# Graph network on one core: the node stages' software pipelines as a loop on each engine

## Chip, core and metric

The kernel runs on one core of one Trainium2 chip. The metric is the device time of one execution in microseconds (us). Engine names are those of the profile: PE (matrix engine; PEld is its weight load), DVE (vector), ACT (scalar), POOL (GpSimd) and SP (the engine that issues most transfers); a q behind the name means the engine's sequencer, which reads the instructions and issues them.

## What is computed

Four graph layers over 50,000 nodes of 128 float32 features and 25,000 edges, with a residual and a layer norm after each:

```python
edge_index = jnp.stack([src, dst])
x = _layernorm(x + _L0(x, edge_index, edge_weight, ...))      # two GCN layers, then W_agg
x = _layernorm(x + _L1(x, edge_index, ...))                   # mean of neighbours, relu
x = _layernorm(x + _L2(x, edge_attr_128, edge_index, ...))    # sum of edge features, LN, silu MLP
x = _layernorm(x + _L3(edge_index, edge_type, x, ...))        # two relational layers
# each layer: messages of edges -> segment_sum by target node -> products with weights
agg = jax.ops.segment_sum(msg, dst, num_segments=n)
out = x @ Ws.T + bs + (agg / cnt[:, None]) @ Wn.T + bn + bias
```

## The kernel before

After a front part that sorts the edges on the chip (up to about 372 us of the span), five pairs of stages follow one another: an edge stage, which gathers rows of the source nodes, multiplies them with 0/1 matrices and stores a sum for each node in DRAM, and a node stage, which reads the sums and applies the weights. The edge stages are `l0a`, `l0b`, `l1`, `l3a`, `l3b`; the node stages behind them are `d0`, `d1`, `d2`, `d3a`, `d3b`. This case is about the node stages.

A node stage works on 98 groups (`GROUPS`) of 512 nodes. The work on a group is cut into small stages, each on one engine: a load (SP), transposes and products (PE), copies out of PSUM and activations (ACT), averages, residuals and row statistics (DVE), powers and some element-wise work (POOL), a store (SP). Every engine runs its own list through `pipeline(engine, n, unroll, stages)`. An entry is a stage with its lag: in step t the stage handles group t - lag. The order in the list is the order of issue inside a step, and with n = 98 and `lag_max` the largest lag (after the smallest is taken off) there are n + lag_max steps. `unroll` is 8; `slot` is the group modulo 8 and picks the buffer, `q` is the group divided by 8, and `i` is the group. Semaphores count groups, so a stage waits for `i + 1` of its producer, or for `i - 3` where a buffer of a ring of four must be free; loads wait on a semaphore for each slot, with a value made from `q`. `later(i, behind)` leaves such a wait out for the first groups. `SETTLE` in DVE's lists (in `row_stats`) is a drain: the sequencer stops until DVE is through. DVE's list ends with the row statistics: a drain, `bn_stats` of four rows (L1116), a drain, `bn_aggr` (L1122), for d2, d3a and d3b another drain, then the two moment instructions (L1128, L1129) for each norm.

The waits are written out by the engines' `wait_ge`. DVE's `average` (L1157, output nT) waits for the loaded sums (`in`), for the inverse spread over partitions by PE (`iv`) and for products three groups back (`mm`). In d3a and d3b the statistics wait for `mm` of their own group, `add_beta` for POOL's `scaled` and, in d3b, PE's `shifted`. On PE the products of d0 (L1603 to L1620) wait for `xT`, `nT` and `act`. On SP and POOL, `held` waits and raises a counter in one instruction (L503, L632). SP's transfers take their rows of DRAM from `i`, as `table[bass.ds(i * ROWS, p * K), :]`; loads run eight groups ahead of their use.

Two places already have a loop on the engine, both in the front part: `lows` on DVE (L908 to L912) and `counted` on PE (L1486 to L1491), each with a body of 28 short steps and waits against values made from the loop's index. All of the node stages are written out step by step in Python.

Of the kernel before, what the change touches and what calls it, by code (L numbers as in the profile page):

```python
# [50 lines left out]
IN_RANGE = "the table is built on the chip from counts of tiles and groups, which bound it"  # L51

def pipeline(engine, n, unroll, stages):

    ahead = min(item[1] for item in stages if item)
    stages = [item and (item[0], item[1] - ahead) for item in stages]
    lag_max = max(item[1] for item in stages if item)  # L60

    def step(j, u):
        for item in stages:
            if item is SETTLE:
                engine.drain()  # L65
                continue
            stage, lag = item
            slot = (u - lag) % unroll
            q = j + (u - lag - slot) // unroll
            i = q * unroll + slot  # L70
            if not isinstance(i, int) or 0 <= i < n:
                stage(i, q, slot)

    for t in range(n + lag_max):
        step(t // unroll, t % unroll)

# [5 lines left out]
def program(nc, t, out):  # L83

    ctx = ExitStack()
    with ctx:
# [412 lines left out]
        def _(sp):  # L499
# [57 lines left out]
            def nodes(phase, front, front_free, late, ready, dest, lag):  # L557
# [42 lines left out]
                def store(i, q, slot):  # L600
# [3 lines left out]
                                 xout[0:p, slot % 4, :, :]).then_inc(s[f"st{slot % 4}"].sem, 16)  # L604

                pipeline(sp, GROUPS, 8, [(load, 0)] + [(late_load(*item[:-1]), item[-1]) for item in late] + [(store, lag)])
                stores_done(sp, phase)
                stage_end(sp)
# [19 lines left out]
        def _(pool):  # L628
# [165 lines left out]
            beside("d0", (), lambda: scatter("src", as_turned))  # L794
            edges("l0b", 2)
            beside("d1", ("add", "x2", "root0"), lambda: pipeline(pool, GROUPS, 8, [(add_x, 4), (join, 8), (power("d1", 0, "var", None, False), 12)]))
            edges("l1", 3)
            beside("d2", ("hrs", "rstd", "rstd2"), d2)
            edges("l3a", 4)
            beside("d3a", ("scaled", "rstd"), lambda: pipeline(pool, GROUPS, 8, [(scale("d3a", 0), 8), (power("d3a", 0, "var", "rstd"), 6)]))  # L800
            edges("l3b", 5)
            beside("d3b", ("scaled", "rstd", "rstd2"), lambda: pipeline(pool, GROUPS, 8, [(scale("d3b", 1), 8), (power("d3b", 0, "var", "rstd"), 6),
# [991 lines left out]
```

## Time and profile before

| | us |
|---|---|
| median of 3 runs | 4302.34 |
| lowest, highest | 4301.41, 4302.42 |
| the profiled execution's own time | 4301.41 |
| its span, first to last instruction | 4299.6 |

The profile is of one execution. Its page gives busy times, a chain of the work that ended last, and the transfers; the trace behind it can be asked for one stretch, engine or line. Times in it are from the span's start. "Idle before" is the time that an engine stood still ahead of an instruction, with what ended it; "issue" there means that nothing the profile shows was waited for. Three numbers such as 53/57/71 are the least, median and greatest duration in ns of one instruction. Short instructions on an engine overlap at their ends, so the pace is to be read from starts. The granted clock is TensorE's, as a share of full speed; over the whole span it is 0.943.

### The profile page before, as it was taken

To read this page: it belongs to the slowest core of one execution; us is meant where nothing else is said; L and a number is where in the kernel's file an instruction comes from. 1 tells how busy PE (TensorE), PEld (TensorE's weight loads), DVE (VectorE), ACT (ScalarE), POOL (GpSimd) and SP (SyncE) were. 2 spreads that over 40 slices of the span, in tenths; PEclk is the share of its full clock that TensorE was granted. 3 is DMA by queue.
4 is the path that set the end of the run, shared out by engine and by line. 5 is a ranking of instruction groups with operands and counts; after the bars stand their busy time and mean duration, and the time that the engine had idled before them with its cause. 6 is when DMAs were issued, how large, how long until landed. Compare 5 with 4: busy or idle time off the path is not lost.

```text
span 4299.6 us, 82569 instructions
## 1 busy us (share of the span) xinstructions
PE 3573.2 (83%) x18554; PEld 2238.7 (52%) x18662; DVE 3393.7 (79%) x13347; ACT 2210.1 (51%) x4608; POOL 2943.6 (68%) x3313
## 2 busy tenths in 40 slices
PE   4674999999688999687999999995788774788776
PEld 1221444688234666234899999993334441334443
DVE  8996754466765788644999999998887998879998
ACT  0000367433156888443666666663266661366776
POOL 4764654577776999675666666664775886757887
PEclk6876999999899999899999999997899997999999
DMA  3334567787257887345555555542577883577775
GB/s 87 95 93 66 162 211 242 269 280 248 80 163 241 287 285 259 125 153 183 163 170 169 175 168 175 169 149 70 154 228 243 264 255 106 174 242 248 249 251 193
DMA packets 536158, 811.17 MB, mean 189 GB/s; under 512 B 129246, under 2 KB 184006, under 8 KB 535710
## 3 DMA queue, kind: packets, MB, share of 16 engines
q1 hardware_dynamic: 318844, 532.13, 39.3%
q10 hardware_dynamic: 162769, 169.41, 11.7%
q0 software_dynamic: 54096, 104.47, 9.0%
q8 instruction: 182, 2.98, 0.3%
q14 instruction: 267, 2.18, 0.2%
HBM read 493.49 MB, written 311.41 MB: 187 GB/s over the span
## 4 chain that ended last, share of the span: by engine, by line
PE 53%; DVE 20%; POOL 8%; issue 8%; DVEq 5%; DMA 5%; ACT 1%; POOLq 1%; ACTq 0%; another core or an unknown queue 0%; SPq 0%
PE ps L1553 16%; DVE stat L1116 5%; PE ps L1718 4%; POOL got L711 4%; DVEq L65 4%; PE ps L1699 4%; PE ps L1700 4%; POOL records_by_dst L661 4%; DVE hit L1065 3%; PE ps L1678 2%; PE ps L1620 2%; DVE mv L1122 2%; PE ps L1619 2%; PE ps L1679 2%; PE ps L1709 2%
## 5 line engine op out<-in xcount | busy, mean ns | idle before, releaser
L746 POOL TENSOR_TENSOR rstd<-vare,neg_half 128x4 f32<-128x4 f32 x686 | 705.7, 1029 | 361.8 <-DVE vare L1129 361.0
L1553 PE MATMUL ps<-hit,got 128*128 128x512 bf16 x1148 | 460.2, 401 | 240.5 <-DVE hit L1065 114.2
L1315 ACT ACTIVATE evac<-ps 128x512 f32<-128x512 f32 x392 | 234.0, 597 | 685.1 <-PE ps L1553 661.6
L1553 PE MATMUL ps<-hit,rest 128*128 128x512 bf16 x1148 | 461.0, 402 | 95.4 <-DVE hit L1065 94.4
L711 POOL DMA_INDIRECT got<-nodes_l,sorted_by_dst x392 | 394.0, 1005 | 165.6 <-issue 108.7
L1553 PE MATMUL ps<-hit,tail 128*128 128x512 bf16 x1148 | 458.3, 399 | 1.6 <-issue 0.4
L1553 PEld LDWEIGHTS ps<-hit,got 128*128 x1172 | 118.8, 101 | 583.9 <-issue 489.7
L1157 DVE TENSOR_TENSOR nT<-sums,ps 128x512 f32<-128x512 f32 x392 | 267.9, 683 | 179.9 <-PE ps L1598 126.3
L1300 ACT ACTIVATE ps<-zeros 128x512 f32<-128x512 f32 x588 | 344.3, 598 | 27.7 <-SPq L420 9.6
L711 POOL DMA_INDIRECT got_pair<-in_x,sorted_by_dst x196 | 199.6, 1018 | 199.9 <-PE ps L1553 127.7
L1337 ACT ACTIVATE aff<-ps,shift,rstd 128x128 f32<-128x128 f32 x784 | 290.6, 448 | 22.0 <-POOL shift L751 22.0
L661 POOL DMA_INDIRECT records_by_src<-record,place_src x196 | 219.0, 1117 | 95.4 <-issue 59.2
L661 POOL DMA_INDIRECT records_by_dst<-row,place_dst x196 | 202.8, 1035 | 104.4 <-issue 103.8
L1065 DVE TENSOR_SCALAR hit<-node_of,node_at_dst 128x512 bf16<-128x512 f16 x879 | 261.6, 365 | 10.6 <-SPq L420 10.6
L1735 PE MATMUL ps<-xin,ident 128*128 128x512 f32 x392 | 208.0, 612 | 66.6 <-DVE nT L1157 66.6
L1347 ACT ACTIVATE xT<-ps 128x512 f32<-128x512 f32 x294 | 173.4, 590 | 170.7 <-PE ps L1665 167.3
L711 POOL DMA_INDIRECT got<-nodes_c,sorted_by_dst x196 | 199.2, 1016 | 82.4 <-issue 51.9
L1122 DVE BATCH_NORM_AGGREGATE mv<-stat 128x2 f32<-128x6 f32 x2744 | 229.2, 154 | 33.5 <-issue 1.6
L1739 PEld LDWEIGHTS ps<-w_r,nT 128*128 128x128 f32 x1568 | 205.9, 192 | 93.7 <-issue 93.7
L735 POOL TENSOR_TENSOR aff<-aff,g 128x512 f32<-128x512 f32 x196 | 248.6, 1268 | 2.1 <-ACT aff L1337 1.2
L761 POOL DMA_INDIRECT rel_get<-rel_unit,sorted_by_dst x196 | 193.8, 989 | 71.5 <-issue 71.5
L711 POOL DMA_INDIRECT got<-nodes_a,sorted_by_src x196 | 193.6, 988 | 70.9 <-issue 54.0
(277 smaller groups left out, 10101.6 us busy)
## 6 DMA issues: line engine op xcount, KB each, us to landing
nodes_l<-xout SPq DMA_DIRECT2D x196, 256.0 KB, 3.1
xin<-nodes_l SPq DMA_DIRECT2D x196, 256.0 KB, 2.7
sums<-sums_l SPq DMA_DIRECT2D x196, 256.0 KB, 2.9
sums_l0a<-evac_pair ACTq DMA_DIRECT2D x98, 256.0 KB
sums_l<-evac_pair ACTq DMA_DIRECT2D x98, 256.0 KB
sums<-sums_l0a SPq DMA_DIRECT2D x98, 256.0 KB
sums_l0b<-evac ACTq DMA_DIRECT2D x98, 256.0 KB
sums<-sums_l0b SPq DMA_DIRECT2D x98, 256.0 KB
```

The lines of the kernel that those rows point to most:

```text
L661: pool.indirect_dma_start(out=rec_d[name], out_offset=bass.IndirectOffsetOnAxis(ap=place[name][:, k:k + 1], axis=0), in_=of(k), in_offset= ...
L711: pool.indirect_dma_start(out=BUFFERS[name].got[0][:, k % RING, :], out_offset=None, in_=table, in_offset=bass.IndirectOffsetOnAxis(ap=sor ...
L735: pool.tensor_tensor(aff[:, slot, :, :], aff[:, slot, :, :], g3[:, layer:layer + 1, :].to_broadcast([P, K, D]), ALU.mult).then_inc(s["scal ...
L746: pool.tensor_tensor(rstd[:, n, at, :], vare[:, n, at, :], neg_half[:, :], ALU.pow)\
L1065: dve.tensor_scalar(hit[:, i % HITS, :], node_of[:, :], node_at[by][:, i:i + 1], None, ALU.is_equal)\
L1116: dve.bn_stats(stat[:, n, k, :], buf[:, slot % buf.shape[1], k, :])
L1122: dve.bn_aggr(mv[:, n, slot % 4, k, :], stat[:, n, k, :])
L1157: dve.tensor_tensor(nT[:, slot % 4, :], sums[:, slot, :], ps[:, bank + slot % banks, :], ALU.mult).then_inc(s["nT"].sem, 1)
L1300: last = act.activation(ps[:, BANKS * h + g % BANKS, :], zeros[:, :], ACT.Copy)
L1315: act.activation(w.evac[h][:, slot, :], ps[:, BANKS * h + g % BANKS, :], ACT.Copy).then_inc(s["out"].sem, 1)
L1337: last = act.activation(dest[:, slot % ring, k, :], rows[:, slot % rows.shape[1], k, :], ACT.Identity, bias=shift[:, n, at, k:k + 1], scal ...
L1553: last = pe.matmul(into, part.rearrange("p a d -> p (a d)"), w.hit[:, i % w.hits, :], start=False, stop=False, skip_group_check=True)
```

## The change

`pipeline` writes out only the first `first` steps and the steps from `end` on. Those between run in a loop on the engine (`engine.Fori`), whose body is 16 steps and whose index j is a register: i and q become expressions of j, `slot` stays a constant. `first` is the smallest multiple of 16 not below lag_max + 4; `end` is 96 for n = 98.

```diff
-def pipeline(engine, n, unroll, stages):
+def pipeline(engine, n, unroll, stages, tail=1):
...
     lag_max = max(item[1] for item in stages if item)
+    body = 2 * unroll
+    first = -(-(lag_max + 4) // body) * body
+    end = (n - tail) // body * body
 
     def step(j, u):
         for item in stages:
...
-    for t in range(n + lag_max):
+    for t in range(first):
+        step(t // unroll, t % unroll)
+    with engine.Fori(first // body, end // body) as j:
+        for u in range(body):
+            step(2 * j + u // unroll, u % unroll)
+    for t in range(end, n + lag_max):
         step(t // unroll, t % unroll)
```

All engines' lists in the five node stages go through `pipeline`, except POOL's in d0 (it sorts the edges by source there) and d2. The edge stages and the front part are untouched.

## Rows read from the trace of the kernel before

**Rows 1.** The page: its head, and part 1, busy us (share of the span) x instructions.

```profile
span 4299.6 us, 82569 instructions
...
PE 3573.2 (83%) x18554; PEld 2238.7 (52%) x18662; DVE 3393.7 (79%) x13347; ACT 2210.1 (51%) x4608; POOL 2943.6 (68%) x3313
```

**Rows 2.** Busy time in d0, d1, d2, d3a, d3b: PE, PEld, DVE, ACT, POOL; clock; DMA.

```profile
850.00:1000.00 150.00, 150.00 (x1158) 128.27 (x1157) 99.53 (x159) 56.58 (x105) 117.98 (x106) 1.00 0.88 281
1420.00:1650.00 230.00, 230.00 (x1123) 140.95 (x1121) 185.43 (x815) 204.26 (x439) 216.75 (x188) 1.00 0.88 287
2200.00:2750.00 550.00, 550.00 (x3855) 499.56 (x3855) 519.75 (x2247) 361.26 (x772) 354.62 (x505) 1.00 0.57 172
3310.00:3500.00 190.00, 145.19 (x693) 90.62 (x693) 172.75 (x757) 127.62 (x315) 153.19 (x190) 1.00 0.84 263
3950.00:4200.00 250.00, 194.29 (x824) 113.24 (x824) 234.45 (x1294) 178.27 (x473) 211.00 (x296) 1.00 0.76 249
```

**Rows 3.** The chain that ended last, by line, in d3b (3950 to 4200).

```profile
by line: DVE stat L1116 34.6%; DVEq L65 20.3%; DVE mv L1122 13.7%; DVE aff L1249 11.7%; issue 6.9%; DVE vare L1129 5.4%; DVE negmean L1128 4.9%; DVE nT L1157 2.6%; DVEq L1248 0.0%
```

**Rows 4.** Timeline of DVE in d3b: start us, us, what, [idle before].

```profile
3993.58 0.67 DVE L1249 TENSOR_TENSOR aff<-aff,ps 128x512 f32<-128x512 f32 x1
3994.35 0.89 DVE L1116 BATCH_NORM_STATS2 stat<-ps 128x6 f32<-128x128 f32 x4
...
3997.12 0.16 DVE L1129 TENSOR_SCALAR vare<-mv 128x4 f32<-128x4 f32 x1
3997.20 0.67 DVE L1157 TENSOR_TENSOR nT<-sums,ps 128x512 f32<-128x512 f32 x1
3997.79 0.67 DVE L1249 TENSOR_TENSOR aff<-aff,ps 128x512 f32<-128x512 f32 x1
```

**Rows 5.** Timeline of DVE in d3a.

```profile
3400.17 0.69 DVE L1157 TENSOR_TENSOR nT<-sums,ps 128x512 f32<-128x512 f32 x1
...
3402.97 0.17 DVE L1128 TENSOR_SCALAR negmean<-mv 128x4 f32<-128x4 f32 x1
...
3403.14 0.69 DVE L1157 TENSOR_TENSOR nT<-sums,ps 128x512 f32<-128x512 f32 x1
```

**Rows 6.** The loops of the front part by source line: ns least/median/most, first and last start.

```profile
L908 DVEq FUSED_REGOPS  x336: 53/57/71, 121.2 to 332.3; - x168
L908 DVE TENSOR_SCALAR low_hit<-node_of,low_dst x196: 332/352/545, 111.7 to 172.9; 128x512 bf16<-128x512 f16 x196
...
L1491 PEldq COMPARE_BRANCH  x12: 76/208/231, 130.1 to 333.3; - x12
```

**Rows 7.** Waits by source line: DVE ahead of the averages, PE ahead of d0's products.

```profile
L1156 DVEq EVENT_SEMAPHORE  x376: 49/50/2809, 800.4 to 4268.3; - x188
...
L1614 PEldq EVENT_SEMAPHORE  x94: 147/300/872, 801.7 to 1066.2; - x94
```

**Rows 8.** Drains at the stages' ends (line 420).

```profile
L420 PEldq DRAIN  x6: 1778/2332/3412, 372.3 to 4284.4; - x6
L420 DVEq DRAIN  x6: 10/124/723, 375.2 to 4290.8; - x6
```

**Rows 9.** The page, part 3: the queues that fetch instructions.

```profile
q8 instruction: 182, 2.98, 0.3%
q14 instruction: 267, 2.18, 0.2%
```

**Rows 10.** The page, part 6: a load, median us from issue to landing.

```profile
xin<-nodes_l SPq DMA_DIRECT2D x196, 256.0 KB, 2.7
```

**Rows 11.** SP's waits in d0, d1, d3a (total, times, longest); issue of a load.

```profile
SPq L503 <- DVE xout L1172: 47.8, 48, 1.1
...
SPq L503 <- ACT xout L1337: 80.2, 63, 2.1
...
SPq L503 <- PE ps L1739: 74.7, 63, 1.6
...
L570 SPq DMA_DIRECT2D sums<-sums_l0a x98: 382/447/1772, 747.0 to 1050.1; - x98
```

## The prediction

> **What bounds the kernel now.** I read the page first: PE is busy 83% of the span and DVE 79% [rows 1], an average over stages that cannot price this change, since the change touches only the five node stages. So I asked for one undisturbed stretch of each. In d0 (850 to 1000 us), d1 (1420 to 1650) and d2 (2200 to 2750) PE is busy for the whole stretch, 150.00 of 150.00, 230.00 of 230.00 and 550.00 of 550.00 us; in d3a (3310 to 3500) it is busy 76% and DVE 91%, in d3b (3950 to 4200) 78% and 94%, all at a granted clock of 1.00 [rows 2]. The chain of work that ended last says the same: in d3b it runs through DVE's statistics, drains and products, with PE nowhere in it [rows 3]. So in d0, d1 and d2 a cost counts where PE's array would run dry, in d3a and d3b where DVE's next instruction comes later.
>
> **What is moved into a loop.** n is 98 and the body 16 steps. For a lag_max (after `ahead` is taken off) of up to 12, first is 16 and end 96: steps 16 to 95, 80 of them, run as five passes with four taken branches back. DVE's and PE's largest lags are 10 and 9, so all ten of their pipelines are of this kind; SP's in d1, d2 and d3b (14, 13, 13) start at 32 and have 64 steps in four passes. POOL's work in d0 and d2 does not go through `pipeline` and stays straight. Tile slots stay constants (`slot` depends on u alone), so no compute instruction gets another address or another duration. Three things are new: every wait against i or q compares with a register; SP's transfers take their DRAM row from one; and each pass ends in a branch.
>
> **A wait against a register.** The kernel has two short loops already, in `lows` (DVE) and `counted` (PE). There each such wait is an instruction of its own, FUSED_REGOPS, with a median of 57 ns on DVE [rows 6]. Today one wait of a stage rides on the engine's instruction and the others share an EVENT_SEMAPHORE: the one ahead of the averages takes 50 ns for two semaphores at once [rows 7]. Between ends of 57 ns (the row alone) and 260 ns (the loop's pace: one wait and one low_hit take 308 ns, 168 of them in the 51.7 us from 121.2 to 172.9, and a low_hit needs some 50 of issue) I take 80 ns with its issue, nearer the row.
>
> Where is it uncovered? In d3b DVE's step is 4.21 us (3993.58 to 3997.79) with the array of DVE empty at each drain: the product ends at 3994.25 and the statistics start at 3994.35 [rows 4]. The wait for `mm` stands just there, so its 80 ns are added whole. The three waits of `average` (in, iv, mm) follow the last drain; ahead of them only the four moment instructions are queued, the last from 3997.12 to 3997.28, and nT started at 3997.20 [rows 4]. Three waits make 240 ns where 50 stood; the cover eats most of the 190 that are added, and I take 70 (0 to 190). The two waits of add_beta lie under nT's 0.67 us: nothing, as long as nT is longer than 160 ns. Sum for d3b 0.15 us a step (0.06 to 0.27), times 80: 12 us. In d3a, with a step of 2.97 us (3400.17 to 3403.14), one pair of moment instructions begins at 3402.97, 0.17 ahead of nT [rows 5]: the same three waits show 100 instead of 70, 0.18 a step, 14 us.
>
> In d0 to d2 the cover is PE's queue. PE's sequencer reaches the drain at a stage's end 2332 ns (median; 1778 at least) before the array is through, while DVE's is 124 ns ahead [rows 8]. A step of d0 is 22 products, so 1158 in 150 us make 2.85 us a step [rows 2]; seven waits of 80 ns lie beside that, so the lead shrinks but stays. A wait now stops the sequencer where before the first one stopped only the queue; in d0 PE's sequencer waits 300 ns in the median for `act` and `nT` as it is, with the array never idle [rows 2, 7]. I take 0.05 us a step for what shows now and then, 4 us for each of the three: 12. With that cover gone it would be some 0.2 us a step, 16 us a stage. Sum of the waits: 12 + 14 + 12 = 38 us.
>
> **The branch back.** Where the loop's head is still with the engine, the rows give its whole price: COMPARE_BRANCH 76 to 231 ns on PE [rows 6]. But those bodies are 28 short steps. The page's instruction queues moved 2.98 MB in 182 packets (PE) and 2.18 MB in 267 (the others) for 82,569 instructions [rows 1, 9]: 16 and 8 KB a packet, 62 bytes an instruction, so a packet holds some 256 or 128 of them. DVE's body in d3b is 25 instructions and 6 waits times 16, about 500, or four packets; in d2 some 800; PE's in d2 130 matmul halves and 15 waits times 16, over 2300. I expect the head of such a body to be fetched anew at each taken branch. No row shows a fetch that an engine waits for; the bounds are 0.2 us (no fetch, the branch alone) and 2.7, what a 256 KB load takes from issue to landing [rows 10]; one that is queued behind other transfers can be longer, so for the range I let it go to 4. A packet is smaller, but the queues are as full, so I take 2.5. In d3a and d3b DVE has no lead and nothing gives the time back: 2 stages x 4 x 2.5 = 20 us. In d0 to d2 PE's 2.3 us of queued work cover all but about 0.5: 3 x 4 x 0.5 = 6 us. DVE's, ACT's and POOL's there fall under the step's distance between producer and user; d2, where DVE's busy share is 94%, is taken with 2 us. Sum 28.
>
> The page "Runtime: NRT & Kernel Launch" of the Trainium skill (section "Instruction fetch mechanics") speaks against this change too: a taken branch to code outside the two blocks that an engine holds stops it for a DMA fetch, and blocks are of 256 instructions. With its block size the bodies of DVE in d3a (about 330 instructions) would mostly fit and the sum would be 10 us less; the trace has packets half that long on the queue shared by DVE [rows 9], and the sum goes by those.
>
> **SP's transfers.** Their row now comes from a register, and no row has one on SP; the issue of a load of sums takes 447 ns in the median as it is. I take 0.1 us more for each (bounds 0 and 0.4, another whole issue) [rows 11]. SP waits 1.0 us of a step in d0 (47.8 us, 48 times), 1.27 in d1 (80.2 in 63) and 1.17 in d3a (74.7 us over 64 steps), against 4 x 0.1 + 3 x 0.08 = 0.64 more in d0. Hidden, and the loads run eight groups ahead, which also covers SP's own fetches.
>
> **Sum.** 38 + 28 = 66 us on the profiled execution's 4301.41 (span 4299.6): 4367; the median of the runs is 0.9 above that execution, so 4368.
>
> **Rivals.** *Only the waits* (the bodies stay with the engines, or fetches are ahead of need): 38 us, or 10 if the covers hold everywhere, plus 40 branches at 0.2 of which the 8 of d3a and d3b count: 4314 to 4342. For it: no fetch is waited for anywhere in this trace. Against: bodies of two to ten packets.
> *SP becomes the bound.* If a transfer costs 0.3 us more, d0 needs 4 x 0.3 + 0.24 = 1.44 against 1.0 idle, 0.44 x 80 = 35 us; d3a 0.27 x 80 = 22; d1, with five transfers and four waits, (1.82 - 1.27) x 64 = 35. Together 92 on top: 4460. It decides from 0.2 us a transfer in d0. For it: SP is in order, and its stores, late loads and loads share it.
> *Nothing shows*: within 8.6 us, if DVE's queue hides both waits and fetches.
> *Faster*: the straight code needs 5.16 MB of instruction packets [rows 9]; the node stages keep the DMA busy for 0.57 to 0.88 of their time [rows 2]. If transfers and not PE set the pace of d0, d1 and d3a, and the bodies stayed resident, taking away that 0.5% of the DMA's time would give up to 5 us of their 930 (98 steps of 2.85, 3.65 and 2.97), and, if a straight fetch now holds DVE up at each of its 20 or so packets of d3b by 0.5 us, 10 more: 4287 to 4297. It decides from the point where bodies fit and waits cost under 20 ns. Against it: PE busy throughout in d0 and d1.
>
> **Chances.** Waits and fetches as summed (4335 to 4410) 0.54; only the waits 0.15; SP the bound 0.17; nothing shows 0.08; faster 0.06. Faster by over 0.2%, which is about what a measurement of this kernel can tell from no change, 0.06; within 0.08; slower 0.86. The range 4312 to 4450 leaves out the last two and the upper half of SP's case.
>
> **What the profile of the changed kernel would show.** Right: DVE's step in d3b 4.30 to 4.48 us and in d3a 3.03 to 3.2 where they are 4.21 and 2.97; four idle stretches of 1.5 to 4 us a stage on DVE, put down to "issue", 16 steps apart; FUSED_REGOPS at the waits' lines; PE still busy 97% or more in d0 to d2; the edge stages as they were. Wrong: an idle stretch of PE at each branch in d0 to d2 beyond 1 us (its queue did not cover); SP without waits in d0 (SP's case); no idle stretch at the passes' ends (bodies resident).

## The result, and the profile after

| | before | after |
|---|---|---|
| median, us | 4298.86 (6 runs) | 4370.40 (6 runs) |
| lowest to highest, us | 4292.77 to 4302.42 | 4364.56 to 4379.02 |
| ratio, with its 95% interval | | 1.0177 [1.0164, 1.0190] |
| the profiled execution's own time, us | 4301.41 | 4378.53 |

The loop makes the kernel 1.8% slower, by 71.5 us in the medians and by 77 between the two profiled executions. From here on a line number of after is 8 above that of before.

The head of the page, part 1 and the two queues that fetch instructions (packets, MB, share), to be held against [rows 1, 9]:

```profile
span 4376.6 us, 89998 instructions
...
PE 3605.9 (82%) x18662; PEld 2250.3 (51%) x18662; DVE 3417.7 (78%) x13347; ACT 2210.7 (51%) x4608; POOL 2963.4 (68%) x3313
...
q8 instruction: 157, 2.57, 0.3%
q14 instruction: 272, 2.23, 0.2%
```

DVE, ACT and POOL have the same number of compute instructions (PE's count before lacks some records), and some 7300 others are new. PE's queue fetches 25 packets fewer, so some of its bodies did stay with it; the other engines' queue fetches 5 more, though five passes now share one body.

To find the stage that pays, I take the end of SP's last drain in each stage. Each column holds an edge stage, which is untouched, and the node stage behind it. The columns scatter: d0's reads 725.6 to 734.1 us over all kernels of this case although its step is 2.860 us in every one, and d2's 1224.5 and 1230.1 in two kernels whose steps are both 9.288. So a difference of less than some 8 us is believed only where the distances between DVE's starts of nT, the steps, show it too.

| us | d0 | d1 | d2 | d3a | d3b |
|---|---|---|---|---|---|
| before | 732.1 | 661.9 | 1224.5 | 605.4 | 731.1 |
| after | 732.3 | 670.0 | 1256.7 | 620.1 | 752.9 |
| difference | +0.2 | +8.1 | +32.2 | +14.7 | +21.8 |

The windows of the five stages, chosen as in [rows 2] and moved by what the stages ahead lost (busy time of PE, PEld, DVE, ACT, POOL; clock; DMA share; GB/s):

```profile
850.00:1000.00 150.00, 150.00 (x1156) 128.16 (x1157) 99.39 (x158) 57.40 (x106) 116.73 (x107) 1.00 0.86 280
1420.00:1650.00 230.00, 226.04 (x1105) 138.70 (x1104) 195.31 (x796) 200.51 (x430) 212.34 (x185) 1.00 0.87 281
2200.00:2750.00 550.00, 535.03 (x3684) 485.00 (x3683) 497.47 (x2161) 346.49 (x741) 346.92 (x481) 0.98 0.54 164
3350.00:3540.00 190.00, 139.79 (x660) 86.39 (x660) 167.78 (x720) 121.22 (x300) 148.99 (x180) 1.00 0.82 249
4005.00:4255.00 250.00, 188.18 (x769) 109.02 (x767) 218.40 (x1208) 165.82 (x438) 198.68 (x274) 0.97 0.73 230
```

In d0 PE is still busy for all of the 150 us. In d2, where it was busy for all 550, it now lacks 15.0, and it does 3684 products where it did 3855: 4.4% less work for 2.7% less busy time. So the gaps are not all; part of the busy time is slower.

**d2, PE at a branch back** (timeline: start, length, what, [idle before]):

```profile
2273.52 1.95 PE L1726 MATMUL ps<-w_o,hidT 128*128 128x128 f32 x16
2275.30 1.04 PE L1717 MATMUL ps<-ident,hid 128*128 128x128 f32 x8
...
2285.54 1.83 PE L1726 MATMUL ps<-w_o,hidT 128*128 128x128 f32 x7 [2.57 <-issue]
2289.02 2.29 PE L1726 MATMUL ps<-w_o,hidT 128*128 128x128 f32 x9 [1.65 <-issue]
2291.11 1.61 PE L1717 MATMUL ps<-ident,hid 128*128 128x128 f32 x8
```

The first two rows are an ordinary step: 16 products in 1.95 us. At the branch the array stands for 2.57 us, does 7 of the 16, stands for 1.65 us, and does the rest. Both gaps are put to "issue": no semaphore was waited for. The queue that fetches PE's instructions shows what came meanwhile. In the ten microseconds from the branch (2281 to 2291) it brings three packets, where the straight code has one in about 17 us (34 in 590):

```profile
q8 instruction: 3, 0.05, 2.0%
```

They start between 2282 and 2283, between 2286 and 2287, and between 2290 and 2291: the first as the array runs dry, the second just before the second gap (2287.37 to 2289.02). The granted clock of the same place:

```profile
2270.00:2280.00 10.00, 10.00 (x72) 9.04 (x70) 9.42 (x40) 6.09 (x13) 6.34 (x9) 1.00 0.50 145
2282.00:2286.00 4.00, 1.43 (x11) 1.22 (x11) 3.69 (x12) 3.00 (x8) 2.87 (x5) 0.93 0.92 284
2286.00:2289.00 3.00, 1.37 (x7) 1.08 (x6) 2.33 (x23) 0.67 (x2) 1.44 (x2) 0.50 0.41 122
2289.00:2292.00 3.00, 2.98 (x14) 2.98 (x15) 0.56 (x1) 0.00 (x0) 2.64 (x5) 0.50 0.04 11
2292.00:2300.00 8.00, 8.00 (x54) 7.15 (x53) 3.69 (x8) 3.07 (x6) 2.27 (x4) 0.98 0.33 87
```

From 2286 to 2292 TensorE runs at 0.50 of full speed, 1.2 GHz where it had 2.4: it had just stood still. The two parts of `w_o` take 4.12 us instead of 1.95 and the transposes behind them 1.61 instead of 1.04. Gaps 4.2 us, slower products 2.7: together 6.9, and this step lasts 16.38 us by DVE's starts where the others last 9.29. The four long steps are 16.38, 17.05, 17.65 and 17.36 us, 31.3 more than four ordinary ones. That is d2's whole loss of 32.

The source lines of the loop's branch back name the stall (ns least/median/most; line 79 is the loop; the first row is d0, from 800 to 1100 us, the second d2, from 2150 to 2950, and the last branch of each stage is not taken):

```profile
L79 PEldq COMPARE_BRANCH  x5: 76/207/216, 870.6 to 1053.7; - x5
...
L79 PEldq COMPARE_BRANCH  x5: 83/4122/4409, 2281.1 to 2906.8; - x5
```

PE's body is 771 instructions in d0 and 2239 in d2, counted between two branches. The branch costs 0.2 us in the one and 4.1 to 4.4 in the other. At each of d2's four branches the array's first gap is 1.55 us shorter than the branch: that much work was queued.

**d3b, DVE at a branch back:**

```profile
4046.11 0.16 DVE L1137 TENSOR_SCALAR vare<-mv 128x4 f32<-128x4 f32 x1
4050.00 0.69 DVE L1165 TENSOR_TENSOR nT<-sums,ps 128x512 f32<-128x512 f32 x1 [3.73 <-issue]
...
4053.14 0.87 DVE L1124 BATCH_NORM_STATS2 stat<-aff 128x6 f32<-128x128 f32 x4 [0.80 <-issue]
...
4055.12 0.69 DVE L1165 TENSOR_TENSOR nT<-sums,ps 128x512 f32<-128x512 f32 x1
```

DVE stands for 3.73 us, and the step after it is long too (5.12 us from nT to nT; the next is 4.29). There are four such places, 16 steps apart, with 2.98 to 4.01 us of idle time. The long steps come to 16.1 us more than ordinary ones. The ordinary step is 4.29 us by its median against 4.21 before, so the other 6 us are those 0.08 times 80. (By the mean step, 4.553 us against 4.244 over the loop's 80, it is 24.7 us.)

**d3a, DVE in an ordinary step**, before (the rows between those of [rows 5]) and after:

```profile
3400.77 0.69 DVE L1246 TENSOR_TENSOR aff<-aff,b 128x512 f32<-128x512 f32 x1
3401.55 0.89 DVE L1116 BATCH_NORM_STATS2 stat<-ps 128x6 f32<-128x128 f32 x4
...
3403.05 0.16 DVE L1129 TENSOR_SCALAR vare<-mv 128x4 f32<-128x4 f32 x1
```

```profile
3460.88 0.17 DVE L1137 TENSOR_SCALAR vare<-mv 128x4 f32<-128x4 f32 x1
3461.03 0.69 DVE L1165 TENSOR_TENSOR nT<-sums,ps 128x512 f32<-128x512 f32 x1
3461.64 0.69 DVE L1254 TENSOR_TENSOR aff<-aff,b 128x512 f32<-128x512 f32 x1
3462.49 0.89 DVE L1124 BATCH_NORM_STATS2 stat<-ps 128x6 f32<-128x128 f32 x4 [0.16 <-issue]
...
3464.14 0.69 DVE L1165 TENSOR_TENSOR nT<-sums,ps 128x512 f32<-128x512 f32 x1
```

The step is 3.11 us where it was 2.97 [rows 5]. At each of the four taken branches DVE stands a further 0.53 to 0.56 us, 2.2 us in all, although the sequencer's next instruction comes 0.3 us behind the branch: the branch back, the new value of the index and two register waits follow one another with nothing queued. This is one of the four:

```profile
3448.49 0.69 DVE L1165 TENSOR_TENSOR nT<-sums,ps 128x512 f32<-128x512 f32 x1 [0.54 <-PE ps L1606]
```

The rest of the loss is in every step. The wait's own instruction, by source line, and what DVE's statistics waited for in the stage (us, times), both from 3340 to 3600 us:

```profile
L1164 DVEq ALU_OP  x40: 40/40/40, 3346.6 to 3584.3; - x40
```

```profile
L1124 DVE BATCH_NORM_STATS2 stat<-ps x328: 278/281/301, 3341.6 to 3599.0; 128x6 f32<-128x128 f32 x164
its engine sat idle before it (us, times) until:
  issue: 13.1, 80
```

A register wait is mostly an ALU_OP of 40 ns that works out the value, not the FUSED_REGOPS of the front part [rows 6]. Ahead of the statistics, where the drain has emptied the array, it stands uncovered: each of the 80 steps in the loop has 0.16 us of idle time there, where before it was 0.09 (3401.46 to 3401.55). The moments-to-nT start distance went from 0.09 (3403.05 to 3403.14) to 0.15 us.

**SP's waits** (d0 from 850 to 1000; d3a from 3350 to 3540), against 47.8 us in 48 waits and 74.7 in 63 [rows 11]. In d0:

```profile
SPq L511 <- DVE xout L1180: 24.2, 47, 0.7
```

In d3a it is 40.8 us in 60.

A step of d0 now leaves SP idle for 0.51 us instead of 1.00; I take the 0.49 of difference for what registers cost SP, and it is hidden, as d0's step is 2.860 us before and after.

**Which bodies are fetched again.** The packets on the two instruction queues say which bodies stay with their engine. In 180 us of d0 (870 to 1050) PE's queue fetches 11 packets before and none after, so its body of 771 stays. In 270 us of d3b, some four passes, the queue of the other engines shows this before (3965 to 4235) and after (4010 to 4280):

```profile
q14 instruction: 28, 0.23, 0.3%
...
q14 instruction: 42, 0.34, 0.4%
```

It fetches more than the straight code needed. So does PE's in d2: 34 packets in 590 us (2160 to 2750) before, 40 after. A body that is fetched again at each branch costs more packets than straight code.

### The profile page after: what moved, and what is told of

The parts are those of the page before. It is cut to its first block, busy times and chain, and to the rows that moved or that the text cites. A ratio compares the mean times of both kernels' runs of the same rounds, so it can differ in the third digit from the quotient of the medians.

```text
span 4376.6 us, 89998 instructions
## 1 busy us (share of the span) xinstructions
PE 3605.9 (82%) x18662; PEld 2250.3 (51%) x18662; DVE 3417.7 (78%) x13347; ACT 2210.7 (51%) x4608; POOL 2963.4 (68%) x3313
## 3 DMA queue, kind: packets, MB, share of 16 engines
q8 instruction: 157, 2.57, 0.3%
## 4 chain that ended last, share of the span: by engine, by line
PE 51%; DVE 19%; issue 9%; POOL 8%; DVEq 6%; DMA 5%; ACT 1%; POOLq 0%; ACTq 0%; SPq 0%
PE ps L1561 16%; DVEq L68 5%; DVE stat L1124 5%; PE ps L1726 4%; POOL got L719 4%; PE ps L1707 4%; PE ps L1708 4%; POOL records_by_dst L669 4%; DVE hit L1073 3%; PE ps L1686 2%; PE ps L1717 2%; PE ps L1628 2%; PE ps L1627 2%; DVE mv L1130 2%; PE ps L1687 2%
## 5 line engine op out<-in xcount | busy, mean ns | idle before, releaser
L1561 PE MATMUL ps<-hit,got 128*128 128x512 bf16 x1172 | 469.9, 401 | 333.4 <-DVE hit L1073 215.4
L1561 PE MATMUL ps<-hit,rest 128*128 128x512 bf16 x1172 | 470.4, 401 | 0.0
L1561 PE MATMUL ps<-hit,tail 128*128 128x512 bf16 x1172 | 469.4, 400 | 0.0
L1345 ACT ACTIVATE aff<-ps,shift,rstd 128x128 f32<-128x128 f32 x784 | 290.5, 448 | 21.8 <-POOL shift L759 21.8
L1561 PE MATMUL ps<-hit_pair,got_pair 128*128 128x512 bf16 x586 | 224.7, 383 | 25.4 <-DVE hit_pair L1073 14.5
```

The lines of the kernel that those rows point to most:

```text
L1345: last = act.activation(dest[:, slot % ring, k, :], rows[:, slot % rows.shape[1], k, :], ACT.Identity, bias=shift[:, n, at, k:k + 1], scal ...
L1561: last = pe.matmul(into, part.rearrange("p a d -> p (a d)"), w.hit[:, i % w.hits, :], start=False, stop=False, skip_group_check=True)
```

## The experiments

Eleven kernels, each timed in three rounds against the kernel before on the same chip. "Long step" is a step over 0.9 us above its stage's median. The stage columns are read as above, from the profiled execution of each.

| kernel | median, us | ratio [95%] | d0 | d1 | d2 | d3a | d3b |
|---|---|---|---|---|---|---|---|
| one pass | 4297.17 | 1.0000 [0.9990, 1.0009] | 732.5 | 661.6 | 1230.1 | 602.1 | 732.0 |
| hint, all loops | 4332.95 | 1.0079 [1.0062, 1.0096] | 734.0 | 665.4 | 1227.6 | 618.6 | 738.3 |
| body of 8 | 4331.23 | 1.0079 [1.0063, 1.0096] | 732.8 | 664.1 | 1235.1 | 618.2 | 739.6 |
| DVE alone | 4336.32 | 1.0098 [1.0081, 1.0114] | 725.6 | 664.4 | 1229.9 | 617.7 | 748.6 |
| PE alone | 4323.68 | 1.0059 [1.0042, 1.0075] | 726.0 | 661.8 | 1257.9 | 604.2 | 727.2 |
| PE and DVE | 4367.47 | 1.0162 [1.0145, 1.0179] | 728.7 | 664.3 | 1259.1 | 621.6 | 746.8 |
| heads aligned | 4353.27 | 1.0127 [1.0110, 1.0144] | 730.6 | 663.8 | 1246.1 | 619.9 | 751.7 |
| hint, d0 to d2 only | 4303.22 | 1.0008 [0.9998, 1.0019] | 734.1 | 665.5 | 1225.2 | 609.3 | 728.3 |
| hint, on PE only | 4342.18 | 1.0102 [1.0077, 1.0128] | 726.0 | 668.0 | 1226.3 | 617.8 | 754.4 |
| PE alone, aligned | 4322.99 | 1.0054 [1.0037, 1.0072] | 727.1 | 661.7 | 1251.5 | 607.4 | 728.0 |
| DVE, d3a and d3b, hint | 4323.84 | 1.0057 [1.0040, 1.0075] | 728.3 | 664.5 | 1222.9 | 619.1 | 740.3 |

### One pass: registers without a branch

```diff
-    with engine.Fori(first // body, end // body) as j:
-        for u in range(body):
-            step(2 * j + u // unroll, u % unroll)
+    passes = (end - first) // body
+    with engine.Fori(1, 2) as j:
+        for u in range(passes * body):
+            step(first // unroll - 2 * passes + 2 * passes * j + u // unroll, u % unroll)
```

> The same steps (from first to 96) stand in a loop that is passed once: every wait and every row of a transfer still comes from the loop's register, but no branch is taken back. If the time lost at the branches is a fetch of the loop's head (theory A), that part goes and only the registers' price stays: d3a 12 us longer than before and d3b 7 us, d1 and d2 within 3 us of before, in all about 4318 us. If the registers themselves are what costs in d1, d2 and d3b (theory B), nothing changes against the changed kernel: about 4370 us.

Measured 4297.17 us, the same as before. That missed what was expected, and the trace shows why: it has not one ALU_OP more than before on DVE's waits, since an index that takes one value was turned into constants (DVE has 191 ALU_OP in the whole kernel, one for each loop more than the 186 before, where the changed kernel has 1511). So the run says nothing of the register waits. It says that the frame of the loop, with its one branch that is not taken, is free.

### The hint ahead of the branch back

```diff
-    with engine.Fori(first // body, end // body) as j:
+    with engine.bass.Fori(first // body, end // body, engines=OrderedEngineSet([engine.engine]),
+                          hint_back_edge=True) as j:
```

Measured 4332.95. That is 3 us over the 4315 to 4330 expected. The hint is an instruction (BRANCH_PREFETCH_HINT, 31 to 60 ns) early in each pass. d2 has no long step left and its mean step is 9.288 us, exactly that of before; PE's branch there lasts 0.36 us in the median. The register waits are all still there, and the 3.10 us step of d3a stays. It stands 36.5 us over the kernel before, timed beside it (4296.42), where the changed kernel stood 71.5 over, so 35 us were fetches at the branches; and in d2 the waits cost nothing.

The hint does not only start the fetch earlier. The instruction queues in d3b of this kernel, 270 us again (3977 to 4247):

```profile
q14 instruction: 3, 0.02, 0.0%
```

These are 3 packets where after has 42 and the straight code 28, and none on PE's queue. So DVE's body of 487 instructions in d3b, fetched anew at every branch in after, stayed here. In d2, where PE's 2240 can't stay, PE's queue fetches 36 packets in 590 us (2160 to 2750) against 40 in after and 34 before.

### A body of 8 steps

```diff
-    body = 2 * unroll
+    body = unroll
...
-            step(2 * j + u // unroll, u % unroll)
+            step(j, u)
```

> A body of 8 steps instead of 16: twice the branches, bodies half as long (DVE 163 instructions in d1, 243 in d3b, 381 in d2; PE 1120 in d2). Theory A: no fetch where a body spans at most three packets of 128, so the stretches in d1 and d3b go and PE's in d2; DVE's 381 in d2 are the limit and may keep a stretch of 3 us, now nine or ten times. In all 4320 us, or up to 4350 if d2 keeps DVE's. Theory B (each branch costs about 4 us whatever the body): twice the loss, about 4430 us.

Measured 4331.23, between the 4320 and the 4350 of what was expected, and as with the hint, with twice the branches. Every body but one now fits: the only long steps are nine in d2, 11.9 to 12.2 us, where DVE's body is 384 instructions, counted from branch to branch, and its next instruction comes 2.8 to 2.9 us behind each branch. PE's body in d2 is 1123 instructions, and its branch lasts 0.22 us at most.

### DVE alone, PE alone, both

```diff
+    if engine.engine == mybir.EngineType.DVE:
+        with engine.Fori(first // body, end // body) as j:
+            for u in range(body):
+                step(2 * j + u // unroll, u % unroll)
+    else:
+        end = first
```

The condition names PE in the second kernel, and PE and DVE in the third.

> The loop on DVE alone, the other engines written out step by step. If DVE's branches cost what they seem to: d1 8 us, d3a 12, d3b 20. In d2 two views differ. If PE's and DVE's stalls add up (each comes at another point of the step, and what one engine loses the other does not get back), DVE alone takes about 3 us a branch, 12 us, in d2 and the whole comes to about 4350 us. If they lie over each other and DVE alone suffices, d2 loses its whole 30 us and the whole is about 4368 us.

Measured 4336.32, far under both the 4350 and the 4368 expected. d3a and d3b pay 12 and 18 us, nearly what they pay in after. d1, where 8 was expected, pays 2.5. d2, where 12 or 30 was, reads 5 more: it has four steps of 11.7 to 12.0 us, because a DVE that comes back 3 us late makes PE wait, but the steps behind them give most of it back, and the mean step of 9.325 us makes 3.

> The loop on PE alone. PE's only body that is fetched anew is d2's (2239 instructions; branches of 4.1 to 4.4 us there, 0.2 elsewhere). With some 1.6 us of work in its queue each costs PE's array 2.6 us. If nothing else is involved, d2 is 4 x 2.6 = 10 us longer than before, the other stages are unchanged, in all about 4307 us. If PE's stall by itself makes d2's 30 us, about 4327 us.

Measured 4323.68. Four stages are as before; d2 is 1257.9, its full loss, with long steps of 17.87, 17.17, 17.43 and 17.68 us. PE's array at its second branch, of this kernel:

```profile
2429.43 1.48 PE L1729 MATMUL ps<-w_o,hidT 128*128 128x128 f32 x7 [3.22 <-issue]
2432.74 2.29 PE L1729 MATMUL ps<-w_o,hidT 128*128 128x128 f32 x9 [1.83 <-issue]
```

The two gaps, and the 7 products between them, need no other engine's loop.

> The loop on PE and DVE, with ACT, POOL and SP written out. DVE alone took 9.7 us of d2's steps (4 branches of 2.43 us), PE alone should take 10. If the two make up the changed kernel's loss in d2 by themselves because they come one after the other in a chain that goes from PE over ACT to DVE and back, d2's four long steps are 16.4 to 17.7 us here too (7 to 8.4 us over the usual 9.29) and the whole is within 5 us of the changed kernel, 4365 us. If each loses only its own share, the long steps are 14.3 us and the whole is 4350 us; what is then missing is SP's fetch (3.3 to 3.7 us in d2) or ACT's.

Measured 4367.47, within 3 us of the changed kernel. The losses of d2 do not add up: its four long steps are 32.4 us over ordinary ones, where PE alone made 33.0 and DVE alone 10.0. DVE's stall there lies under PE's. By the medians of the whole, POOL's, ACT's and SP's loops cost 2 us (69.5 over the kernel before against 71.5). The steps of two stages say more: by the mean step d1 loses 2.3 us here and 5.8 in after, d3b 19.1 and 24.7.

### The loop's head at the start of an instruction packet

```diff
-    with engine.Fori(first // body, end // body) as j:
+    with engine.bass.Fori(first // body, end // body, engines=OrderedEngineSet([engine.engine]),
+                          head_slot={engine.engine: 0}) as j:
```

> The changed kernel with each loop's first instruction placed at the start of a fetch block. Theory: a loop stays with the engine if it spans no more than three packets of 128 instructions (one more is fetched ahead). Then DVE's body in d1 (326) and SP's in d3b (334) lose their stretches of 3.3 to 4.2 us, since from the start of a block they span three; DVE's in d3b (486, four packets) and in d2 (762), SP's in d2 (409) and PE's in d2 keep theirs. d1 gives back 8 us, the whole is 4362 us. If the limit is four packets, d3b gives back 15 more and SP's in d2 goes too: 4345 us. If size alone decides and not the place, nothing changes: 4370 us.

Measured 4353.27, 17 us better than the changed kernel, where the theory had 4362. DVE's body of 326 instructions in d1 and SP's of 334 in d3b stalled at each branch in after and do not here (0.3 to 0.4 us to the sequencer's next instruction). DVE's 486 in d3b and 762 in d2, SP's 409 and PE's 2239 still do. Entering a loop now costs a fetch of its own, 3.5 us on DVE in d0 and in d3b. And d2's long steps became 12.0 to 13.9 us, which I had not foreseen: it is 10 of the 17 us.

### PE alone, its head at the start of a packet

The edits of the last two sections together.

> PE alone loops, and the head of its loop is put at the start of an instruction packet; all else written out. With PE alone looping and its head where it fell, d2's four long steps are 17.2 to 17.9 us against 9.29 (8.2 us each). Theory: there are two fetches a branch, the second 7 products in, where the head's packet ends, and the array runs at clock 0.50 behind the double gap; with the head at a packet's start the second packet has a full packet's worth of time, so one gap is left and the steps are 13.5 to 14 us; d2 is 12 to 16 us shorter than the 1257.9 of that run, 1242 to 1246, and the whole 4308 to 4315. Rival (the second gap is a wait for the hidden layer that comes late because PE was late, wherever the head lies): steps stay at 17 us, d2 at 1255 to 1260 and the whole at 4320 to 4327.

Measured 4322.99; d2 1251.5, long steps 14.59, 14.77, 14.38 and 16.21. PE's array at the second branch, and the clock behind it (0.59):

```profile
2429.97 3.61 PE L1730 MATMUL ps<-w_o,hidT 128*128 128x128 f32 x16 [3.66 <-issue]
```

```profile
2430.00:2434.00 4.00, 4.00 (x22) 4.00 (x23) 2.06 (x21) 0.02 (x1) 2.25 (x4) 0.59 0.15 43
```

There is one gap at each of the four branches instead of two, and all 16 products behind it run without a break: the second gap moves with the place of the head in its packet. PE's queue brings a packet between 2427 and 2428 and the next between 2430 and 2431; with PE alone and the head where it fell, they start between 2426 and 2427 and between 2430 and 2431. The next packet comes as late in both, but here the array has the head's whole packet to work on meanwhile. So I take the second gap for a wait for the next packet, seen when the head's packet holds only a few instructions from the head on. The slow clock behind the gap stays. The size of the gain missed: 10 us less in the long steps (22.8 over ordinary ones against 33.0), 6 in the stage, where 12 to 16 were expected. There was less to give back: the second gaps of the kernel with PE alone, 1.10 to 2.46 us, are 7.0 us together. The branch itself is no shorter here, 4.9 to 5.3 us against 4.8 to 6.3. In the time of the whole kernel the two are not told apart.

### The hint on PE only

```diff
+    hint = engine.engine == mybir.EngineType.PE
...
+                          hint_back_edge=hint) as j:
```

> The changed kernel, with the hint ahead of the branch back given on PE alone; all other engines keep their loops and fetch as before. Theory (PE's fetch in d2 makes that stage's whole 32 us, and nothing elsewhere): d2 goes from 1257 back to 1229 to 1232, since DVE's own fetch there was worth 5 us (1229.9 where DVE alone loops), the other four stages stay within 3 us of the changed kernel's, so 4338 to 4345 us. Rival (the long steps of d2 are the round of all engines' fetches, DVE's 3 us and SP's 3.4 us would take PE's place): d2 stays above 1245 and the time above 4355.

Measured 4342.18, with d2 at 1226.3: the theory's numbers. It stands 41.9 us over the kernel before, timed beside it (4300.31), so PE's hint gives back 30 of the 35 us, all in d2. PE's branch there lasts 0.36 us in the median. DVE's and SP's fetches still stall them in d2 and leave four steps of 11.7 us.

### The loop where PE sets the pace, and only there

```diff
+def pipeline(engine, n, unroll, stages, tail=1, loop=True):
...
+    if loop:
+        with engine.bass.Fori(first // body, end // body, engines=OrderedEngineSet([engine.engine]),
+                              hint_back_edge=True) as j:
...
+    else:
+        end = first
```

with `loop=False` for every engine's list in d3a and d3b.

> The hinted loop in d0, d1 and d2 only; d3a and d3b, where DVE sets the pace, are written out. If the registers' price counts only where DVE sets the pace (13 us in d3a and 7 in d3b of the hinted kernel's 35), these 20 us go and the whole comes to about 4305 to 4312 us. If it is spread over all stages, 4320 us or more.

Measured 4303.22, 1.0008 [0.9998, 1.0019], 2 us under the range expected: the same as before, with three of the five node stages as hinted loops. It beats the changed kernel by 67 us and does not beat the kernel before. No version did.

### DVE's register waits in d3a and d3b by themselves

The last edit turned round: only DVE loops, only in d3a and d3b, with the hint.

> Only DVE loops, only in d3a and d3b, with the hint ahead of the branch; everything else is written out. What is left is the price of the register waits on the engine that sets the pace. Theory: 0.15 us a step in d3a and 0.07 in d3b, 80 steps each, so d3a 617 to 619 against 605.4, d3b 736 to 739 against 731, and 4316 to 4324 us. Rival (the waits of POOL, ACT and SP make up a good part of that price, because statistics, shift and stores form a ring with DVE): under half of it, 4306 to 4312 us.

Measured 4323.84, 23.5 us over the kernel before, timed beside it (4300.31): 13.7 in d3a, 9.2 in d3b. What the statistics of d3a waited for in this kernel, from 3300 to 3560 us:

```profile
L1129 DVE BATCH_NORM_STATS2 stat<-ps x325: 278/281/301, 3302.0 to 3559.9; 128x6 f32<-128x128 f32 x163
its engine sat idle before it (us, times) until:
  issue: 13.9, 80
```

It is the same 0.16 to 0.17 us, 80 times, with every other engine written out. So the price in d3a is DVE's own, and no ring of waits with POOL, ACT or SP is needed for it.

The run does not give the waits wholly by themselves, as its branches are in it. DVE stands 0.53 to 0.60 us at each of the four of d3a, and in d3b the four steps that end at a branch are 5.03 to 5.09 us where the ordinary one is 4.22, 3.3 us in all. So about 2 of the 13.7 and 3 of the 9.2 are the price of branching back with the hint.

## Why the prediction was right, and where it was not

The forecast of 4368 us met a median of 4370.4; the sum of 66 us met 71.5. But its two terms were off in opposite directions, and the closeness is in part luck: for 38 us of waits the run with DVE's alone measured 23.5, some 5 of it branches, and for 28 us of fetches the hint gave back 35, and 48 are what the waits leave of the whole.

| term | predicted, us | shown |
|---|---|---|
| waits, d3a | 14 | 13.7 (DVE alone, hint), of which 2.2 at the branches |
| waits, d3b | 12 | 9.2 in that run, of which 3.3 at the branches; 6 by the step in after |
| waits, d0 to d2 | 12 | 0 (the hinted loops there: mean step of d2 9.288, as before) |
| fetch, DVE, d3a | 10 | 0 (the branches with a held target: 2.2) |
| fetch, DVE, d3b | 10 | 16.1 |
| fetch, d0, d1 (PE) | 4 | 0 (PE alone: 726.0 and 661.8) |
| fetch, d2 | 4 | 31.3 |
| fetch, d1 (DVE) | none | 2.4 by the mean step (DVE alone), 5.8 in after |

**What bounds each stage: right.** PE in d0 to d2, DVE in d3a and d3b. Where PE set the pace the register waits vanished; where DVE did, they showed, in d3a in every step.

**A register wait at 80 ns: right in size, wrong in form.** It is an ALU_OP of 40 ns and the issue behind it. Uncovered, it adds about 0.07 us ahead of the statistics and 0.06 ahead of nT in d3a. In d3b I gave the average's three waits another 70 ns, and the median step grew by 0.08 and not by 0.15. Even that is not DVE's waits alone: with only DVE looped it is 4.22 us, as before, and with every engine looped 4.29, though the 0.16 us ahead of the statistics is there in both. What makes up the difference isn't settled.

**"I take 0.05 us a step for what shows now and then" in d0 to d2: wrong.** Nothing shows (with the hint, the mean steps of the three stages are those of before to 0.002 us). The prediction had the row that says so, PE's sequencer 2.3 us ahead of the array [rows 8], and added 12 us anyway as a hedge.

**Packets of 128 and 256 instructions: right**, and it was the reading of [rows 1, 9] that gave them. **"I expect the head of such a body to be fetched anew": right for the long ones, wrong for d3a.** DVE's 310 instructions and ACT's 343 in d2 stay; 326 stalled or not by where the head lay; 384 in the body of 8 and 486, which was also tried with its head aligned, did not stay. Without a hint all of these bodies behave as if three packets of 128 could stay. With it the limit lies higher: the 487 of d3b stayed, as the 3 packets of that stretch show. PE's bodies of 771 and 1123 stay and 2239 does not, so PE holds more than the others; I had put PE's three stages together without asking how much it holds.

The Trainium skill, "Runtime: NRT & Kernel Launch", section "Instruction fetch mechanics", gives PE room for 2048 instructions and the others 512. For PE the runs agree, 1123 below and 2239 above. For the others it depends: bodies of 384 and 486 are under 512 and were fetched anew without the hint, and 487 stayed with it.

**2.5 us a fetch on DVE: mis-sized.** The idle time is 3.0 to 4.0 us, with a shorter second one behind it, 4.0 us a branch in all.

**"PE's 2.3 us of queued work cover all but about 0.5": this is the step that failed.** The prediction also named it as what would prove it wrong: an idle stretch of PE beyond 1 us at a branch. It cost 7.8 us a branch in d2, not 0.5, by three things that I had not put together. The fetch lasts 4.1 to 4.4 us rather than 2.5, and the lead was 1.55 us there and not the 2.3 read at the stages' ends, so it covers well under half. The lead is spent by the first fetch, and then the next packet is late as well, so a second gap of 1.65 to 3.01 us follows uncovered. And the array that stood still runs at 0.50 of the clock afterwards, which adds 2.7 us. The aligned head took away the second, the hint all three. PE's busy share did not tell: it stayed at 97.3% in d2, which the prediction had named as a sign of being right, since the slow products count as busy.

**SP: right.** 0.49 us more a step in d0 against the 0.64 allowed, inside its 1.0 of idle time. Its own stalls lie under the loads that run eight groups ahead.

**The rivals.** "Only the waits" is what remains with the hint: 4332.95, inside that rival's 4314 to 4342. "Faster" fell on its premise too: PE's queue fetched 0.41 MB less and d0 did not move.

**What stays open.** By the mean step d1 lost 5.8 us in after and 5.0 with the hint on PE only, but 2.3 with PE and DVE alone; DVE's idle stretches at its branches are 3.4 to 4.3 us in the first two and 3.1 to 3.4 in the last. So the loops of ACT, POOL or SP seem to add to it, and which of them and how isn't shown. How many packets each engine can hold is bracketed, not measured. How the hint makes a longer body stay isn't shown either: with DVE alone hinted, the same 487 instructions were fetched anew in d3b (33 packets in 270 us, against 28 before and 35 with DVE's loop unhinted), though the stall was hidden. The place of the head differs between the two, and it was not varied under the hint.

## What to carry to other kernels

Before a written-out stretch becomes a loop, count each engine's instructions in the body against what that engine was seen to hold (here, without a hint, about three packets of 128 on DVE, and between 1123 and 2239 instructions on PE), and give the branch back its hint: that alone was worth 35 us over 89 taken branches. Register waits cost only on the engine that sets the pace, and there only where nothing queued covers them (behind a drain, or behind instructions as short as the wait): keep those stages written out, or put the wait under another instruction. When you credit an engine's queue with covering a stall, ask how long the queue is at that place, how long the stall is, whether a second follows before the queue has filled again, and what the array's clock does after it stood still.

## What the runs showed that was not expected

- A taken branch whose target was not held cost DVE 2.8 to 4.2 us and PE 3.9 to 6.3; one whose target was held cost 0.2 to 0.4 us on the sequencer. Where DVE set the pace, such a branch still took 0.5 us of its time (d3a in after), and a hinted one 0.5 to 0.8 (d3a and d3b, with DVE alone looped).
- The hint ahead of the branch back changed what is fetched, not only when: 3 instruction packets instead of 42 in 270 us of d3b.
- The place of a loop's head within a packet decides whether a body of 326 or 334 instructions is fetched anew, and whether PE's fetch is followed by a second one.
- With the head aligned, entering a loop costs a fetch by itself in most of them, 1.7 to 5.1 us once.
- TensorE's granted clock fell from 1.00 to 0.50 (2.4 to 1.2 GHz) at a branch after 2.57 us of standing still, and was back within the stretch from 2292 to 2300 us (0.98).
- A loop's index that takes one value leaves no register in the code.
